# Quantized feed-forward behind retention attention: the down product ahead of the transposes of q and k, its finish in the same step, and the maximum of h in halves

## The chip, the cores and the metric

The kernel runs on one core of one Trainium2 chip. The metric is device time in microseconds (us); lower is better. The engines are called as in the profile: PE (TensorE, matrix products), DVE (VectorE), ACT (ScalarE), POOL (GpSimd) and SP (SyncE, which here only issues DMA).

## The reference

Sixteen sequences of 512 tokens with 512 features go through one layer. The first half is causal retention attention with 16 heads of 32, without softmax, with xpos rotation and a decay per head; the second is a feed-forward block whose weights are ternary and whose inputs are rounded to 8 bit per token.

```python
x = x + retention(layernorm(x), ctx, ctx)      # q from x; k and v from ctx

def act_quant(x):                              # per token
    scale = 127.0 / clip(max(abs(x)), 1e-5)
    return clip(round(x * scale), -128, 127) / scale

def ffn(x):                                    # x: layernorm(x), 512 -> 2048 -> 512
    gate = silu(act_quant(x) @ ternary(w_gate).T)
    up   = act_quant(x) @ ternary(w_up).T
    h    = gate * up
    return act_quant(h) @ ternary(w_down).T

x = x + ffn(layernorm(x))
```

## The kernel before

The 8192 tokens are 64 tiles of 128 tokens, four to a sequence (chunks 0 to 3). Every engine runs its own program, written by hand; semaphores tie them together. In step `s` the feed-forward works on tile `s` and the attention on tile `n = s + 3` (`LAG`). Steps -4 to -1 (`early_step`) also prepare the weights. Steps 0 to `FIRST - 1` are written out, then a hardware loop (`Fori`, lines 82 to 84) runs bodies of 8 steps, and the rest is written out again. SP's program is written out in full.

In a step PE issues, in this order, `gate(s, 0)` (L858, 8 matmuls of 512 columns), `scores(n)` (L817), `up(s, 0)` (L867), `gate(s, 1)`, `state(n)` (L830, not in chunk 3), `attend(n)` (L842, and L848 but in chunk 0), `up(s, 1)`, `transpose_attn(n)` (L804), `transpose_qk(n + 1)` (L793 for q, L797 for k) and `down(s - 1)` (L881, 16 matmuls). Attention has four PSUM banks, `at_ps`: `scores` writes all of them; afterwards bank 0 takes first the output of `attend` and then that of `down` (`dn_ps`), bank 1 the transposed attention output, banks 2 and 3 the transposed q and k. `scores` therefore waits for the copies out of all banks, among them `y_done`, the mark of `finish` (L644), which reads `dn_ps`. The gate and up outputs, `gu_ps`, hold half of the 2048 columns each: `gate(s, 1)` overwrites what `silu(s, 0)` (L442) reads.

On DVE, `product(s, 0)` and `product(s, 1)` (L617) make h, `max_h` (L622) takes the largest magnitude of all 2048 columns, and `scale_h` (L629, L632, L634) turns it into the factor for ACT. `finish(s - 2)` is the first thing that DVE does in step `s`. On ACT, `round_h` (L447) and `convert_h` (L454) round h; both belong to the step after the one that made h, and stand around `silu(s, 0)` there. `copy_qk` (L401) takes the transposed q and k out of PSUM for the next `scores`. A DMA (L275) transposes the rounded h into `hqT`, which `down` reads.

Lines of the profile are those of the kernel before; the changed kernel's are up to 11 higher (L881 is L892 there, L622 is L624, L644 is L654).

## Time and profile before

| | before |
|---|---|
| median of 3 runs (lowest to highest) | 1065.2 us (1063.36 to 1067.57) |
| the profiled execution: its own time | 1065.28 us |
| its span in the trace | 1063.5 us |
| PE busy | 988.8 us, 93% of the span |
| DVE busy | 848.7 us, 80% |
| ACT busy | 693.1 us, 65% |
| POOL busy | 624.1 us, 59% |
| share of PE in the chain that ended last | 85% |

The span runs from the first to the last instruction; the execution's own time is 1.8 us longer. Matmuls overlap, and the profile models their ends, so the length of a piece of PE's work is best read as the distance from its first row to the first row of the next piece. Steps 2 to 59 begin at 110.57 to 977.67 us, and step 60, the last with attention in it, at 993.09 us.

### The profile page before, as it was taken

The numbers are of one execution on the slowest core, as the hardware profiler recorded it, in microseconds if no ns is written. First come the engines' busy times: TensorE is split into PE (matmuls) and PEld (weight loads), VectorE is DVE, ScalarE is ACT, GpSimd is POOL, SyncE is SP. The second block draws the span as 40 slices with busy tenths as digits, with TensorE's granted clock in tenths as the row PEclk, the third lists the DMA queues.
The fourth block names the chain that finished last, engine by engine and source line by source line (L and its number), as shares of the span: only waits on it lengthen the run. The fifth ranks groups of instructions, "written<-read, shape, count | busy, mean of one in ns | idle before, by whom it ended". The sixth has DMA issues, their size and how long they took to land.

```text
span 1063.5 us, 27580 instructions
## 1 busy us (share of the span) xinstructions
PE 988.8 (93%) x11014; PEld 557.4 (52%) x11014; DVE 848.7 (80%) x1312; ACT 693.1 (65%) x670; POOL 624.1 (59%) x903
## 2 busy tenths in 40 slices
PE   2557999999999999999999999999999999999985
PEld 2434555555555555555555555555555555555532
DVE  4887878897888878888888888788888888888752
ACT  5785666766676667666666666676666766666552
POOL 4766556765665566566655665576557656666200
PEclk9988999999999999999999999999999999999999
DMA  9922344434443444343434443444444434442223
GB/s 365 382 55 55 85 97 104 100 92 92 102 94 88 105 91 101 88 107 92 102 86 100 100 96 90 100 98 97 91 100 96 101 90 100 96 100 51 61 64 70
DMA packets 201282, 111.34 MB, mean 105 GB/s; under 512 B 171344, under 2 KB 171344, under 8 KB 200144
## 3 DMA queue, kind: packets, MB, share of 16 engines
q1 hardware_dynamic: 201168, 109.61, 41.2%
q8 instruction: 98, 1.61, 0.6%
q14 instruction: 16, 0.13, 0.0%
HBM read 50.86 MB, written 16.78 MB: 64 GB/s over the span
## 4 chain that ended last, share of the span: by engine, by line
PE 85%; DVE 8%; DMA 3%; ACT 2%; issue 2%; SPq 0%; DVEq 0%; ACTq 0%
PE gu_ps L867 21%; PE gu_ps L858 19%; PE at_ps L881 19%; PE at_ps L817 7%; PE at_ps L842 5%; PE at_ps L848 4%; PE at_ps L793 3%; PE at_ps L797 2%; PE at_ps L804 2%; DVE pmax L622 2%; PE at_ps L830 2%; DMA ffn<-in_w_gate_t 1%; DMA stage_up<-ffn 1%; DVE ffn L617 1%; ACT ffn L467 1%
## 5 line engine op out<-in xcount | busy, mean ns | idle before, releaser
L858 PE MATMUL gu_ps<-wgu,xqT 128*128 128x512 bf16 x1024 | 243.9, 381 | 6.5 <-ACT ffn L442 5.7
L881 PE MATMUL at_ps<-stage_up 128*128 128x512 bf16 x1024 | 234.5, 383 | 13.7 <-DMA stage_up<-ffn 13.7
L867 PE MATMUL gu_ps<-wgu,xqT 128*128 128x512 bf16 x1024 | 244.5, 382 | 0.0
L447 ACT ACTIVATE ffn<-ffn,hqs 128x2048 f32<-128x2048 f32 x64 | 128.2, 2003 | 128.4 <-DVE hqs L634 128.4
L617 DVE TENSOR_TENSOR ffn<-gu_ps,ffn 128x1024 f32<-128x1024 f32 x128 | 155.7, 1217 | 67.9 <-PE gu_ps L867 67.9
L344 POOL TENSOR_TENSOR ve<-mv,eps 128x1 f32<-128x1 f32 x64 | 15.4, 241 | 327.1 <-DVE mv L595 327.1
L442 ACT ACTIVATE ffn<-gu_ps,sgu 128x1024 f32<-128x1024 f32 x128 | 141.7, 1107 | 71.6 <-PE gu_ps L858 59.9
L858 PEld LDWEIGHTS gu_ps<-wgu,xqT 128*128 128x128 bf16 x1024 | 100.1, 98 | 130.2 <-ACT ffn L442 7.2
L881 PEld LDWEIGHTS at_ps<-stage_up 128*128 128x128 bf16 x1024 | 100.6, 99 | 124.2 <-DMA stage_up<-ffn 15.6
L568 DVE TENSOR_TENSOR sm<-at_ps,causal_sb 128x1024 f32<-128x1024 f32 x128 | 148.5, 1199 | 6.3 <-PE at_ps L817 6.2
L867 PEld LDWEIGHTS gu_ps<-wgu,xqT 128*128 128x128 bf16 x1024 | 90.5, 98 | 112.7 <-issue 13.6
L622 DVE TENSOR_REDUCE pmax<-ffn 128x1 f32<-128x2048 f32 x64 | 145.6, 2276 | 0.1
L401 ACT ACTIVATE qkT<-at_ps 128x1024 f32<-128x1024 f32 x64 | 65.6, 1025 | 103.6 <-PE at_ps L797 103.6
L454 ACT ACTIVATE ffn<-ffn 128x2048 bf16<-128x2048 f32 x64 | 121.5, 1898 | 0.0
L600 DVE TENSOR_REDUCE amax<-xn 128x1 f32<-128x512 f32 x64 | 43.9, 686 | 77.4 <-ACT xn L420 77.3
L355 POOL TENSOR_TENSOR kr<-c_sb,tab 128x512 f32<-128x512 f32 x64 | 81.3, 1271 | 11.7 <-DMA tab<-in_tables 9.9
L817 PE MATMUL at_ps<-qkT 32*128 32x128 f32 x2048 | 79.3, 290 | 7.9 <-ACT qkT L401 3.5
L817 PEld LDWEIGHTS at_ps<-qkT 32*128 32x128 f32 x2048 | 66.6, 192 | 37.8 <-issue 21.0
L359 POOL TENSOR_TENSOR kr<-kr,ktmp 128x512 f32<-128x512 f32 x64 | 83.5, 1304 | 5.0
L356 POOL TENSOR_TENSOR ktmp<-c_sb,tab 128x512 f32<-128x512 f32 x64 | 84.7, 1323 | 0.0
L359 POOL TENSOR_TENSOR qr<-qr,qtmp 128x512 f32<-128x512 f32 x63 | 80.9, 1284 | 4.9
L355 POOL TENSOR_TENSOR qr<-xn,tab 128x512 f32<-128x512 f32 x63 | 81.9, 1300 | 1.2 <-ACT xn L413 0.9
(77 smaller groups left out, 1369.3 us busy)
## 6 DMA issues: line engine op xcount, KB each, us to landing
x_sb<-in_x SPq DMA_DIRECT2D x64, 256.0 KB, 2.6
c_sb<-in_ctx SPq DMA_DIRECT2D x64, 256.0 KB, 2.8
out<-ffn SPq DMA_DIRECT2D x64, 256.0 KB, 2.1
tab<-in_tables SPq DMA_DIRECT2D x8, 512.0 KB, 12.0
ffn<-in_w_gate_t SPq DMA_DIRECT2D x4, 1024.0 KB, 11.7
stage_up<-in_w_up_t SPq DMA_DIRECT2D x4, 1024.0 KB, 18.7
ffn<-in_w_down_t SPq DMA_DIRECT2D x4, 1024.0 KB, 8.1
xqT<-xq SPq DMA_TRANSPOSE x64, 2.4
```

The lines of the kernel that those rows point to most:

```text
L355: g.tensor_tensor(dst, src, tab[:, cos, c, :], ALU.mult).then_inc(products, 1)
L359: g.tensor_tensor(dst, dst, tmp, ALU.add).then_inc(rotated, 1)
L442: a.activation(gs[:, half, :], gu_ps[:, 0, :], ACT.Silu, scale=sgu[:, t.k % 4, 0:1]).then_inc(silu_done, 1)
L447: a.activation(pr[:, t.k % 2, :], pr[:, t.k % 2, :], ACT.Copy, scale=hqs[:, t.k % 2:t.k % 2 + 1], bias=MAGIC).then_inc(h_rounded, 1)
L454: a.activation(hq[:, :], pr[:, t.k % 2, :], ACT.Copy, bias=-MAGIC).then_inc(hq_done, 1)
L568: v.tensor_tensor(sm[:, 2 * pair:2 * pair + 2, :], at_ps[:, 2 * pair:2 * pair + 2, :], causal_sb[:, :, :], ALU.mult).then_inc(masked, 1)
L617: v.tensor_tensor(pr[:, t.k % 2, 1024 * half:1024 * (half + 1)], gu_ps[:, 1, :], gs[:, half, :], ALU.mult).then_inc(prod_done, 1)
L622: v.tensor_reduce(pmax[:, :], pr[:, t.k % 2, :], AX.X, ALU.max, apply_absolute_value=True).then_inc(pmax_done, 1)
L817: done = mm(at_ps[:, j, cols], kT[r, cols], qT[r, cols], start=True, stop=True)
L858: last = mm(gu_ps[:, 0, 512 * c:512 * (c + 1)], xqT[:, t.k % 4, k, :], wg[:, k, 1024 * half + 512 * c:1024 * half + 512 * (c + 1)], start= ...
L867: last = mm(gu_ps[:, 1, 512 * c:512 * (c + 1)], xqT[:, t.k % 4, k, :], wu[:, k, 1024 * half + 512 * c:1024 * half + 512 * (c + 1)], start= ...
L881: last = mm(dn_ps, hqT[:, t.k % 2, k, :], wd[:, k, :], start=(k == 0), stop=(k == KB - 1))
```

## The change

- PE issues `down(s - 1)` between `transpose_attn(n)` and `transpose_qk(n + 1)`.
- DVE issues `finish(s - 1)` at the end of step `s`, behind `residual(n)`, instead of in the next step. The program ends one step earlier for that.
- `max_h` works on the halves of h, the first ahead of `product(s, 1)` and the second behind it. A new instruction, `floor_h`, scales the first half's maximum and bounds it from below; `scale_h` then scales the second half's and takes the larger one. `residual(n)` moves behind `scale_h`.
- ACT issues `round_h(s)` in the step that made h, ahead of `copy_qk(n + 1)`, and `convert_h(s)` behind it; `ln2_apply` moves ahead of `silu(s, 1)`, and `convert_x` ahead of `round_h`.
- SP stores the output at the end of the step, and orders its loads anew. `FIRST` is 3, so the loop has 7 bodies instead of 6.

```diff
-FIRST = 4
+FIRST = 3
...
-                if t.exists():
-                    round_h(t)
                 if s.exists():
                     silu(s, 0)
-                if t.exists():
-                    convert_h(t)
                 if (n + 1).exists():
                     ln1_apply(n + 1)
+                if (n - 1).exists():
+                    ln2_apply(n - 1)
                 if s.exists():
                     silu(s, 1)
-                if (n - 1).exists():
-                    ln2_apply(n - 1)
                 if n.exists():
                     copy_attn(n)
                 if (n - 1).exists():
                     round_x(n - 1)
+                    convert_x(n - 1)
+                if s.exists():
+                    round_h(s)
                 if (n + 1).exists():
                     copy_qk(n + 1)
-                if (n - 1).exists():
-                    convert_x(n - 1)
+                if s.exists():
+                    convert_h(s)
...
+            def max_h(t, half):
+
+                wait(dve, prod_done, t.times(2, half + 1))
+                v.tensor_reduce(pmax[:, half:half + 1], pr[:, t.k % 2, 1024 * half:1024 * (half + 1)], AX.X, ALU.max,
                                 apply_absolute_value=True).then_inc(pmax_done, 1)
+
+            def floor_h(t):
+
+                slot = t.k % 4
+                wait(dve, gu_scales, t.times(1, 1))
+                wait(dve, pmax_done, t.times(2, 1))
+                v.tensor_scalar(hfloor[:, :], pmax[:, 0:1], sgu[:, slot, 1:2], 1e-5 / QMAX,
+                                ALU.mult, ALU.max).then_inc(hfloor_done, 1)
...
-                if (s - 2).exists():
-                    finish(s - 2)
...
                 if s.exists():
+                    max_h(s, 0)
+                    floor_h(s)
                     product(s, 1)
+                    max_h(s, 1)
+                    scale_h(s)
                 if n.exists():
                     residual(n)
-                if s.exists():
-                    max_h(s)
-                    scale_h(s)
+                if (s - 1).exists():
+                    finish(s - 1)
...
                 if n.exists():
                     transpose_attn(n)
+                if (s - 1).exists():
+                    down(s - 1)
                 if (n + 1).exists():
                     transpose_qk(n + 1)
-                if (s - 1).exists():
-                    down(s - 1)
```

On PE, around the end of the loop's body, from the `up(s, 1)` of the last step in it (L867): before, `down` (L881) stands last, ahead of the jump back (L83).

```order
L867 MATMUL gu_ps<-wgu,xqT 128x512 x8
L804 MATMUL at_ps<-ident,oT 128x128 x4
L76 REGISTER_ALU x2
L793 MATMUL at_ps<-ident,qr 128x128 x4
L797 MATMUL at_ps<-ident,kr 128x128 x4
L881 MATMUL at_ps<-stage_up 128x512 x16
L83 REGISTER_ALU
L83 COMPARE_AND_BRANCH
```

The same place now: the eight transposes of q and k (now L804 and L808) stand between `down` (now L892) and the jump.

```order
L878 MATMUL gu_ps<-wgu,xqT 128x512 x8
L815 MATMUL at_ps<-ident,oT 128x128 x4
L892 MATMUL at_ps<-stage_up 128x512 x16
L76 REGISTER_ALU x2
L804 MATMUL at_ps<-ident,qr 128x128 x4
L808 MATMUL at_ps<-ident,kr 128x128 x4
L83 REGISTER_ALU
L83 COMPARE_AND_BRANCH
```

So between the jump's place and the last long matmuls there are now eight short ones, and the transposes of q and k end right ahead of the next `gate(s, 0)`.

On ACT, inside the loop, from the copy of the attention output (`oT`) to the first `silu` of the next step: before, `copy_qk` (L401, `qkT`) comes ahead of `round_h` (L447), and `convert_h` (L454) behind the `silu` (L442).

```order
L406 ACTIVATE oT<-at_ps 128x512
L425 ACTIVATE xn<-xn,aqs 128x512
L401 ACTIVATE qkT<-at_ps 128x1024
L76 REGISTER_ALU
L432 ACTIVATE xq<-xn 128x512
L447 ACTIVATE ffn<-ffn,hqs 128x2048
L76 REGISTER_ALU
L442 ACTIVATE ffn<-gu_ps,sgu 128x1024
L454 ACTIVATE ffn<-ffn 128x2048
```

The same stretch now, with `copy_qk` as L403, `round_h` as L449 and `convert_h` as L456:

```order
L408 ACTIVATE oT<-at_ps 128x512
L427 ACTIVATE xn<-xn,aqs 128x512
L76 REGISTER_ALU
L434 ACTIVATE xq<-xn 128x512
L449 ACTIVATE ffn<-ffn,hqs 128x2048
L403 ACTIVATE qkT<-at_ps 128x1024
L456 ACTIVATE ffn<-ffn 128x2048
L76 REGISTER_ALU
L444 ACTIVATE ffn<-gu_ps,sgu 128x1024
```

Both the copy of q and k and the next `silu` now stand behind work on this step's h: the copy behind one pass over 2048 columns, the `silu` behind two.

On DVE, in the first step behind the loop, from the last instruction of `scale_x` (L605) to `finish` (L644): before, the residual (L584, `x`) and one maximum over all of h stand behind the second product (L617), and `finish` behind everything.

```order
L605 RECIPROCAL aqs<-astep 128x1
L617 TENSOR_TENSOR ffn<-gu_ps,ffn 128x1024
L584 TENSOR_TENSOR x<-at_ps,x_sb 128x512
L622 TENSOR_REDUCE pmax<-ffn 128x1
L629 TENSOR_SCALAR hstep<-pmax,sgu 128x1
L632 RECIPROCAL hinv<-hstep 128x1
L634 TENSOR_SCALAR hqs<-hinv,sgu 128x1
L589 BN_STATS bn<-x 128x6
L637 TENSOR_SCALAR so<-hstep,wdq 128x1
L595 BN_AGGR mv<-bn 128x2
L644 SCALAR_TENSOR_TENSOR ffn<-at_ps,so,x 128x512
```

The same place now:

```order
L606 RECIPROCAL aqs<-astep 128x1
L624 TENSOR_REDUCE pmax<-ffn 128x1
L632 TENSOR_SCALAR hfloor<-pmax,sgu 128x1
L618 TENSOR_TENSOR ffn<-gu_ps,ffn 128x1024
L624 TENSOR_REDUCE pmax<-ffn 128x1
L639 TENSOR_SCALAR hstep<-pmax,sgu,hfloor 128x1
L642 RECIPROCAL hinv<-hstep 128x1
L644 TENSOR_SCALAR hqs<-hinv,sgu 128x1
L585 TENSOR_TENSOR x<-at_ps,x_sb 128x512
L654 SCALAR_TENSOR_TENSOR ffn<-at_ps,so,x 128x512
```

The first half's maximum and `floor_h` (L632) stand ahead of the second product, only half a maximum behind it, and the residual and `finish` (now of the step's own `down`) behind the factor for ACT.

## Rows read from the trace of the kernel before

**Rows 1.** Stretches (us from the span's start): busy time of each engine, granted clock.
```profile
110.57:993.09 882.52, 876.98 (x10009) 494.28 (x10008) 734.22 (x1144) 589.74 (x580) 554.96 (x808) 1.00 0.41 95
```

**Rows 2.** Timeline of PE, steps 32 to 35: start, us, instructions merged.
```profile
567.56 1.89 PE L858 MATMUL gu_ps<-wgu,xqT 128*128 128x512 bf16 x8
...
582.69 1.89 PE L858 MATMUL gu_ps<-wgu,xqT 128*128 128x512 bf16 x8
...
592.34 0.60 PE L804 MATMUL at_ps<-ident,oT 128*128 128x128 f32 x4
...
593.84 3.62 PE L881 MATMUL at_ps<-stage_up 128*128 128x512 bf16 x16
597.29 1.89 PE L858 MATMUL gu_ps<-wgu,xqT 128*128 128x512 bf16 x8
599.11 1.17 PE L817 MATMUL at_ps<-qkT 32*128 32x128 f32 x32
...
601.95 1.89 PE L858 MATMUL gu_ps<-wgu,xqT 128*128 128x512 bf16 x8
...
607.82 0.60 PE L804 MATMUL at_ps<-ident,oT 128*128 128x128 f32 x4
...
609.13 3.62 PE L881 MATMUL at_ps<-stage_up 128*128 128x512 bf16 x16
612.58 1.89 PE L858 MATMUL gu_ps<-wgu,xqT 128*128 128x512 bf16 x8
614.52 1.17 PE L817 MATMUL at_ps<-qkT 32*128 32x128 f32 x32
```

**Rows 3.** Timeline of DVE and POOL: the `finish` and the rotated q.
```profile
613.66 0.72 DVE L644 SCALAR_TENSOR_TENSOR ffn<-at_ps,so,x 128x512 f32<-128x512 f32 x1
...
591.51 1.27 POOL L359 TENSOR_TENSOR qr<-qr,qtmp 128x512 f32<-128x512 f32 x1
```

**Rows 4.** Timeline of DVE and ACT behind `up(s, 1)` of step 34.
```profile
608.02 1.23 DVE L617 TENSOR_TENSOR ffn<-gu_ps,ffn 128x1024 f32<-128x1024 f32 x1 [1.23 <-PE gu_ps L867]
...
609.76 2.27 DVE L622 TENSOR_REDUCE pmax<-ffn 128x1 f32<-128x2048 f32 x1
...
609.39 1.03 ACT L401 ACTIVATE qkT<-at_ps 128x1024 f32<-128x1024 f32 x1 [1.84 <-PE at_ps L797]
...
612.84 2.00 ACT L447 ACTIVATE ffn<-ffn,hqs 128x2048 f32<-128x2048 f32 x1 [1.91 <-DVE hqs L634]
614.75 1.09 ACT L442 ACTIVATE ffn<-gu_ps,sgu 128x1024 f32<-128x1024 f32 x1
615.75 1.90 ACT L454 ACTIVATE ffn<-ffn 128x2048 bf16<-128x2048 f32 x1
```

**Rows 5.** Timeline of DVE in step 33 (chunk 0 in the attention).
```profile
591.25 0.69 DVE L600 TENSOR_REDUCE amax<-xn 128x1 f32<-128x512 f32 x1 [1.13 <-ACT xn L420]
```

**Rows 6.** Line 83, the jump on PE's sequencer: ns min/median/max, first and last start.
```profile
L83 PEldq COMPARE_BRANCH  x6: 83/3508/3713, 259.0 to 868.5; - x6
```

**Rows 7.** Timeline of PE at the first jump back.
```profile
259.06 3.62 PE L881 MATMUL at_ps<-stage_up 128*128 128x512 bf16 x16
263.00 1.90 PE L858 MATMUL gu_ps<-wgu,xqT 128*128 128x512 bf16 x8 [0.33 <-issue]
...
266.12 0.73 PE L817 MATMUL at_ps<-qkT 32*128 32x128 f32 x17 [0.52 <-issue]
```

**Rows 8.** Timeline of PE: the transposes at the ends of steps 0 and 1.
```profile
89.19 0.60 PE L804 MATMUL at_ps<-ident,oT 128*128 128x128 f32 x4
...
105.80 0.60 PE L804 MATMUL at_ps<-ident,oT 128*128 128x128 f32 x4
```

**Rows 9.** Timeline of PE: steps 60 to 64.
```profile
1003.45 0.60 PE L804 MATMUL at_ps<-ident,oT 128*128 128x128 f32 x4
...
1040.59 1.89 PE L867 MATMUL gu_ps<-wgu,xqT 128*128 128x512 bf16 x8
...
1055.19 4.91 PE L881 MATMUL at_ps<-stage_up 128*128 128x512 bf16 x16 [5.93 <-DMA stage_up<-ffn]
```

More of the change, by code:

```diff
@@ L76, in wait, with steps @@
     eng.wait_ge(sem, value)
-def steps(eng, one, end=NT + 2):
+def steps(eng, one, end=NT + 1):
     for s in range(-LAG - 1, FIRST):
@@ L277, in step @@
             def step(s):
-                n, t = s + LAG, s - 2
+                n, t = s + LAG, s - 1
+                if t.exists():
+                    transpose_h(t)
+                if n.exists() and (n + 4).exists():
+                    load_ctx(n + 4)
+                if (n - 1).exists():
+                    transpose_xq(n - 1)
+                if n.exists() and (n + 4).exists():
+                    load_x(n + 4)
                 if t.exists():
@@ L281, in step @@
                     sp.dma_start(out_tiles[t.times(1, 0)], yb[:, t.k % 2, :]).then_inc(out_stored[t.k % 2], 16)
-                if (s - 1).exists():
-                    transpose_h(s - 1)
-                if n.exists() and (n + 4).exists():
-                    load_ctx(n + 4)
-                    load_x(n + 4)
-                if (n - 1).exists():
-                    transpose_xq(n - 1)
             first = [Tile(None, c) for c in range(CH)]
@@ L311, in _ @@
             load_ctx_and_tables(first[3])
-            for s in range(-LAG - 1, NT + 2):
+            for s in range(-LAG - 1, NT + 1):
                 step(Tile(None, s))
@@ L618, in product @@
                                 ALU.mult).then_inc(prod_done, 1)
-            def max_h(t):
-                wait(dve, prod_done, t.times(2, 2))
-                v.tensor_reduce(pmax[:, :], pr[:, t.k % 2, :], AX.X, ALU.max,
+            def max_h(t, half):
+                wait(dve, prod_done, t.times(2, half + 1))
+                v.tensor_reduce(pmax[:, half:half + 1], pr[:, t.k % 2, 1024 * half:1024 * (half + 1)], AX.X, ALU.max,
                                 apply_absolute_value=True).then_inc(pmax_done, 1)
+            def floor_h(t):
[4 more added lines that the diff above has]
+                                ALU.mult, ALU.max).then_inc(hfloor_done, 1)
             def scale_h(t):
                 slot, b = t.k % 4, t.k % 2
-                wait(dve, gu_scales, t.times(1, 1))
-                wait(dve, pmax_done, t.times(1, 1))
-                v.tensor_scalar(hstep[:, :], pmax[:, :], sgu[:, slot, 1:2], 1e-5 / QMAX,
+                wait(dve, hfloor_done, t.times(1, 1))
+                wait(dve, pmax_done, t.times(2, 2))
+                v.tensor_scalar(hstep[:, :], pmax[:, 1:2], sgu[:, slot, 1:2], hfloor[:, :],
                                 ALU.mult, ALU.max).then_inc(hstep_done, 1)
```

10 lines of the change are left out of this document (5 added, 5 removed).

## The prediction

> **What bounds the kernel now.** I first read the busy times by stretch. Over steps 2 to 59, 882.52 us, PE is busy for 876.98 us at the full granted clock, 1.00, the upper of its two levels (2.4 GHz) [rows 1]. The kernel there is PE's list of matmuls plus the little that PE waits, so the timeline of PE, step by step, tells what can be won. I call the start of `transpose_attn`, where `up(s, 1)` has ended, T. A step whose attention is in chunk 1 has no wait: 612.58 - 597.29 = 15.29 us [rows 2]. In it `scores` start 1.82 us after the gate, and the second gate 2.84 after them; behind T come 1.31 us of transposes (three equal groups, 0.44 each) and 3.45 us of `down`. The step before it, chunk 0, has less attention and takes 597.29 - 582.69 = 14.60 us; its transposes take 593.84 - 592.34 = 1.50 instead of 1.31, since POOL's rotated q ends at 592.78, later than the transposes of q could start [rows 2, 3]. In chunk 3 a step takes 582.69 - 567.56 = 15.13 us. In chunks 2, 3 and 0 the `scores` mostly start 1.94 us after the gate, 0.12 late: `finish` ends at 613.66 + 0.72 = 614.38, and `scores` start at 614.52 [rows 2, 3].
>
> The third loss is the loop's jump. PE's sequencer spends up to 3.71 us, median 3.51, on it; the 83 ns are those of the jump that isn't taken [rows 6]. It comes to it about 16 matmuls ahead of execution: the first of these jumps starts at 259.0 us, as a `down` starts (259.06) [rows 6, 7]. So 3.45 us of `down` hide nearly all of it. There the next gate starts 263.00 - 259.06 = 3.94 us after `down`, 0.49 late, and the following `scores` come in two pieces with 0.52 us of idle between [rows 7].
>
> **The change, term by term.** *Steps without waits.* `finish(s - 1)` now follows `down(s - 1)` by about 4.1 us after T (0.44 + 3.45, and 0.2 to reach DVE as below), and is done at T + 4.9; `scores` need it at T + 6.6. The wait is gone. The transposes of q stand 3.45 us later, behind POOL's end in every chunk, so chunk 0 loses its 0.19 as well. PE's work stays the same: transposes, `down` and transposes in another order. Chunks 1 and 2 then cost 15.29, chunk 3 15.13 - 0.12 = 15.01, chunk 0 14.60 - 0.12 - 0.19 = 14.29. With 15, 15, 14 and 14 such steps: 458.7 + 210.1 + 200.1 = 868.9 us, 13.6 less than 882.5.
>
> *What must hold for that: ACT.* The copy of q and k was covered by `down`, 3.45 us, and the gate. Now only the gate, 1.82 us, lies between the transposes and `scores`, and ACT has `round_h` ahead of the copy and `convert_h` behind it. From T (607.82 in step 34): the second product starts at + 0.20 and takes 1.23 [rows 2, 4]. The half maximum is not in the trace; it lies between the 0.69 us of 512 columns (L600) and the 2.27 us of 2048 [rows 4, 5]. A line through both gives 1.22, which I take, since such passes grow with their columns. Three small instructions follow, 0.81 us from the maximum's end (612.03) to `round_h` (612.84) [rows 4]. So `round_h` starts at T + 0.20 + 1.23 + 0.04 + 1.22 + 0.81 = T + 3.50, takes 2.00, and the copy (1.03) starts 0.09 before its end, as `silu` does [rows 4]: it ends at T + 6.44. PE takes it up 0.06 to 0.14 later (0.14 is the way from `finish` to `scores` above): T + 6.50 to 6.58. PE itself arrives at T + 1.31 + 3.45 + 1.82 = T + 6.58. Next, `convert_h` ends at T + 8.25 (1.90 less the overlap) and `silu(s + 1, 0)` (1.09) at T + 9.25; `gate(s + 1, 1)` may start at T + 9.31 to 9.39, while PE gets there at T + 6.58 + 2.84 = T + 9.42. Both waits just close. The margin is 0 to 0.1 us, and every 0.1 us beyond it costs 58 x 0.1 = 5.8 us.
>
> *DVE.* Ahead of the second product there are now a half maximum and `floor_h`, 1.22 + 0.3. In chunk 0, the shortest step, DVE idled 1.13 us for `xn` [rows 5]; that goes, as ACT now makes `xn` ahead of `silu(s, 1)`, and `finish` (0.72) leaves the head of the step: 1.85 against 1.52, so the product is not late; without this cover it would be by up to 1.5 us in 14 steps, 20 us.
>
> *DMA.* In the last step `down` started 12.87 us after T [rows 9], with everything up to `hqT` between. Less 1.05 for the half maximum and plus 0.94 for the copy that now stands inside, `hqT` is there at T + 12.8; `down` has its turn at T + 14.29 + 0.44 = 14.7 in the shortest step, 1.9 us later. If SP took that up, `down` would wait. The store of the output, the loads and the transposing of x moved past one another on SP serve later steps. All these I cost at nothing.
>
> *The jump.* Ahead of it stand now eight short transposes, 0.87 us, and the last eight matmuls of `down`, 1.73: 2.60 us of cover instead of 3.45. The lateness at the five taken jumps was 0.49 in the row shown, the largest; the five lie between 0.04 and that, 0.30 on average, so a jump now costs 0.30 + 0.85 = 1.15. With seven bodies six are taken: 6.9 us. The split `scores` of the loop's first step I cost at nothing: they broke at the same matmul at every jump, so the break belongs to a place in the program, and the loop begins one step earlier now; if it stays, up to 6 x 0.52 = 3 us. Steps 2 to 59 then take 868.9 + 6.9 = 875.8, a gain of 6.7.
>
> *The start.* From the transposes of step 0 to those of step 1 PE took 105.80 - 89.19 = 16.61 us, 1.3 us more than a chunk 1 step [rows 2, 8]. The new chain makes `scores` of step 1 wait some 3.3 us (no `down` yet covers `round_h`), and frees about as much behind it, where DVE had the whole maximum and the transposes stood ahead of `down`. I take a gain of 1.0, between 2.4 and a loss of 1.
>
> *The end.* Without attention the steps were bound by the chain up to `hqT`: from T of step 60 to that of step 63 it took 1040.59 + 1.73 - 1003.45 = 38.87 us [rows 9]. Without a copy between, `convert_h` now ends at T + 7.3, `silu` at T + 8.3, and the two products of PE behind it (2 x 1.73) bring the next T at + 11.8: 35.4 for three, a gain of 3.5. The last `down` started 1055.19 - 1042.32 = 12.87 after its T; with half a maximum there instead of a whole one, 1.05 earlier [rows 4, 5, 9]. Step 60 wins 0.1.
>
> **Sum.** 6.7 + 1.0 + 3.5 + 1.1 + 0.1 = 12.4. The profiled execution's own time is 1065.28, 0.1 from the median of 1065.2: 1065.3 - 12.4 = **1053 us**.
>
> **The rivals.** *ACT becomes the bound.* For it: margins of 0 to 0.1 us, on a chain of eight instructions across three engines, repeated in each step. Against it: nearly every link stands in a row. The chain's lateness beyond the margin comes 58 times. At 0.2 us the gain is gone (11.6 us, 1065); from 0.3 us on the change is slower by more than 0.5%, for instance 0.37 us: 1053 + 21.5 = 1074.5. If half a maximum cost as much as the whole one, 1.05 us more, it would be 1053 + 58 x 1.0 = 1111. This is the rival on the slower side.
>
> *The jump is laid bare.* If the sequencer, held by the waits of the transposes of q and k, comes to the jump only when they are through, it costs its full 3.5 + 0.26 us: 6 x 3.8 = 22.6 instead of 6.9, and 1053 + 15.7 = 1069. For it: two of the sequencer's own instructions stand ahead of those transposes. Against it: they stood there before and the lead was 16 matmuls all the same [rows 6, 7]. The Trainium skill, "Runtime: NRT & Kernel Launch", section "Instruction fetch mechanics", says that a taken branch to a place outside the two pages held forces a fetch of that page before execution goes on. By that rule alone each jump is paid in full; the trace agrees with a fetch of this length, but shows it hidden behind what was queued, 3.45 of some 3.8 us.
>
> *Changing between kinds of matmul costs PE.* PE now goes from fp32 transposes to bf16 and back once more per step. The step from bf16 gates to `scores` takes 1.82 where eight gate matmuls alone take 8 x 0.216 = 1.73: 0.09; from `up(s, 1)` to the transposes nothing shows. At 0.09: 58 x 0.09 = 5.2, and 1058. I take nothing, from the nearer row.
>
> **Chances.** The forecast 0.52; the kinds of matmul 0.12 (faster still); ACT as the bound 0.24, of which 0.06 stays faster, 0.08 ends within 0.5% and 0.10 is slower; the jump 0.12, within 0.5%. A measurement of this kernel tells about 0.5%, 5.3 us, from no change. Faster: 0.52 + 0.12 + 0.06 = 0.70; the same: 0.20; slower: 0.10. The likeliest case by itself lies in 1048 to 1058: 1.4 and 2 us of the start, 3 of the split `scores`, 0.3 us per jump either way. The range for all cases goes from 1047 to 1069: below, jumps hidden as before (6 x 0.85 = 5.1 less); above, the jump laid bare, and with it an ACT chain late by up to 0.27 us in each step.
>
> **What would show it.** In the profile after: chunk 1 steps of about 15.3 us and chunk 0 steps of 14.3; no wait of `scores` for `finish`; `round_h` 3.5 us after T, and the copy of q and k directly behind it; `scores` 6.6 us and `gate(s, 1)` 9.4 us after T, with waits for ACT near nothing; six steps longer by about 1.2 us, each at its first gate; three steps of 11.8 us at the end. Wrong it would be if `scores` or `gate(s, 1)` name ACT as what they waited for in most steps, if the jumps cost 3 us or more, or if `down` waits for `hqT`.

## The result, and the profile after

The changed kernel takes 1059.18 us (median of 5 runs, 1056.51 to 1059.66); the kernel before took 1065.72 us beside it (5 runs, 1063.36 to 1067.97). The ratio is 0.993, its 95% interval 0.9908 to 0.9952. That is 6.5 us faster, where 12.4 were forecast: inside the range, 6 us above the predicted 1053. The profiled execution took 1059.56 us itself, 5.7 less than that of before.

Line numbers have moved: `gate` is L869, `up` L878, `scores` L828, `state` L841, `attend` L853 and L859, `transpose_attn` L815, `transpose_qk` L804 and L808, `down` L892; on DVE the product is L618, the maximum L624, the masks L569, `ln1_stats` L533, `finish` L654; on ACT `round_h` is L449, the copy of q and k L403, `convert_h` L456, `silu` L444.

Steps 2 to 59, the stretch of [rows 1], with busy time of PE, PEld, DVE, ACT and POOL, granted clock, DMA share and GB/s:

```profile
110.38:990.18 879.80, 871.40 (x10010) 495.12 (x10008) 706.74 (x1261) 584.37 (x581) 555.00 (x808) 1.00 0.41 96
```

It is 879.80 us where it was 882.52: 2.7 won, not 6.7. PE now idles for 8.4 us in it. In the steady steps it does not idle at all. This is the timeline of PE for one step in chunk 1 (the view ends inside the next gate, hence its x4), and for two later steps, in chunks 3 and 0, to be read against [rows 2]:

```profile
413.84 1.89 PE L869 MATMUL gu_ps<-wgu,xqT 128*128 128x512 bf16 x8
...
429.14 1.03 PE L869 MATMUL gu_ps<-wgu,xqT 128*128 128x512 bf16 x4
...
566.01 1.89 PE L869 MATMUL gu_ps<-wgu,xqT 128*128 128x512 bf16 x8
...
576.25 0.60 PE L815 MATMUL at_ps<-ident,oT 128*128 128x128 f32 x4
576.69 3.62 PE L892 MATMUL at_ps<-stage_up 128*128 128x512 bf16 x16
...
581.01 1.89 PE L869 MATMUL gu_ps<-wgu,xqT 128*128 128x512 bf16 x8
582.83 1.17 PE L828 MATMUL at_ps<-qkT 32*128 32x128 f32 x32
...
585.68 1.89 PE L869 MATMUL gu_ps<-wgu,xqT 128*128 128x512 bf16 x8
...
595.30 1.89 PE L869 MATMUL gu_ps<-wgu,xqT 128*128 128x512 bf16 x8
```

Chunk 1 takes 429.14 - 413.84 = 15.30 us, chunk 3 takes 581.01 - 566.01 = 15.00, chunk 0 takes 595.30 - 581.01 = 14.29. These are the predicted 15.29, 15.01 and 14.29. `scores` start 1.82 us after the gate, T + 6.58 with T = 576.25, and the second gate T + 9.43; no row carries a wait.

DVE and ACT behind the same T, which answer to [rows 4]:

```profile
577.71 1.22 DVE L624 TENSOR_REDUCE pmax<-ffn 128x1 f32<-128x1024 f32 x1
...
580.40 0.75 DVE L654 SCALAR_TENSOR_TENSOR ffn<-at_ps,so,x 128x512 f32<-128x512 f32 x1
```

```profile
579.80 2.00 ACT L449 ACTIVATE ffn<-ffn,hqs 128x2048 f32<-128x2048 f32 x1 [3.20 <-DVE hqs L644]
581.71 1.00 ACT L403 ACTIVATE qkT<-at_ps 128x1024 f32<-128x1024 f32 x1
582.61 1.90 ACT L456 ACTIVATE ffn<-ffn 128x2048 bf16<-128x2048 f32 x1
584.41 1.10 ACT L444 ACTIVATE ffn<-gu_ps,sgu 128x1024 f32<-128x1024 f32 x1
```

The half maximum takes 1.22 us, as taken from the line through 512 and 2048 columns; `round_h` starts at T + 3.55 (forecast 3.50), the copy of q and k directly behind it ends at T + 6.46 (6.44), and `silu` at T + 9.26 (9.25).

The 2.7 us instead of 6.7 come from the loop's jump. PE and DVE at the first jump back, to be read with [rows 7]:

```profile
246.79 1.90 PE L869 MATMUL gu_ps<-wgu,xqT 128*128 128x512 bf16 x8 [0.80 <-issue]
...
253.28 0.46 PE L841 MATMUL at_ps<-c_sb,kr 128*32 128x32 f32 x32
254.41 1.08 PE L853 MATMUL at_ps<-sm,c_sb 128*32 128x128 f32 x32 [0.67 <-DVE sm L569]
```

```profile
246.73 0.17 DVE L596 BATCH_NORM_AGGREGATE mv<-bn 128x2 f32<-128x6 f32 x1
250.25 0.69 DVE L533 BATCH_NORM_STATS2 bn<-x_sb 128x6 f32<-128x512 f32 x1 [3.35 <-issue]
...
253.13 1.23 DVE L569 TENSOR_TENSOR sm<-at_ps,causal_sb 128x1024 f32<-128x1024 f32 x1 [0.73 <-issue]
```

PE's first gate is 0.96 us late (0.80 of it is shown as "issue", which is idle time without a semaphore in it). That was forecast at 1.15. But then DVE, too, stands still for 3.35 us behind its own jump. The masks come late, and PE's `attend` starts 1.13 us after `state`, where it is 0.27 in the steady steps. In the list of all waits (us, times, longest) this is the row

```profile
DVE bn L533 <- issue: 19.7, 6, 3.5
```

six times in the program, 3.3 us each: the six taken jumps. In the kernel before, the next instruction in DVE's program, one of its sequencer's, came 0.26 to 0.29 us after the jump; here it comes 2.97 to 3.52 us after it. Over the six jumps PE's first gate is late by 0.96, 0.81, 0.71, 1.08, 1.21 and 0.71, 5.5 us together, and the step that begins there is longer than 15.30 by 0.84, 0.98, 1.08, 1.09, 0.61 and 0.23, 4.8 us. That makes 10.3, where 6.9 were forecast, all of them for PE's gate.

At the end, which answers to [rows 9], timeline of PE and the clock granted in the last stretch:

```profile
1000.42 0.60 PE L815 MATMUL at_ps<-ident,oT 128*128 128x128 f32 x4
...
1036.45 3.62 PE L892 MATMUL at_ps<-stage_up 128*128 128x512 bf16 x16
1048.32 6.04 PE L892 MATMUL at_ps<-stage_up 128*128 128x512 bf16 x16 [8.26 <-DMA stage_up<-ffn]
```

```profile
1043.00:1053.30 10.30, 4.98 (x12) 1.80 (x13) 0.00 (x0) 0.93 (x1) 0.00 (x0) 0.50 0.28 51
```

From T of step 60 to T of step 63 it is now 36.0 us (38.87 before, 35.4 forecast). The last `down` starts 1048.32 - 1036.45 = 11.87 us after its T, as forecast (12.87 - 1.05 = 11.8), but takes 6.04 us instead of 4.91. PE idled 8.26 us ahead of it, not 5.93, and most of it ran at a granted clock of 0.50, the lower level (1.2 GHz).

### The profile page after: what moved, and what is told of

Its sections match the earlier page's. It is cut to its first block, busy times and chain, and to the rows that moved or that the text cites. A ratio compares the mean times of both kernels' runs of the same rounds, so it can differ in the third digit from the quotient of the medians.

```text
span 1057.7 us, 27901 instructions
## 1 busy us (share of the span) xinstructions
PE 982.5 (93%) x11014; PEld 558.0 (53%) x11014; DVE 823.9 (78%) x1440; ACT 687.5 (65%) x670; POOL 624.0 (59%) x903
## 4 chain that ended last, share of the span: by engine, by line
PE 83%; DVE 8%; issue 5%; ACT 3%; DMA 1%; SPq 0%; DVEq 0%; ACTq 0%
PE gu_ps L878 21%; PE at_ps L892 19%; PE gu_ps L869 18%; PE at_ps L828 6%; PE at_ps L853 6%; PE at_ps L859 4%; PE at_ps L815 3%; PE at_ps L804 2%; PE at_ps L808 2%; DVE sm L569 2%; PE at_ps L841 1%; DMA ffn<-in_w_gate_t 1%; DVE wgu L685 1%; ACT ffn L469 1%; ACT ffn L449 1%
## 5 line engine op out<-in xcount | busy, mean ns | idle before, releaser
L449 ACT ACTIVATE ffn<-ffn,hqs 128x2048 f32<-128x2048 f32 x64 | 128.3, 2004 | 206.9 <-DVE hqs L644 206.9
L869 PE MATMUL gu_ps<-wgu,xqT 128*128 128x512 bf16 x1024 | 244.1, 382 | 10.7 <-ACT ffn L444 6.2
L878 PE MATMUL gu_ps<-wgu,xqT 128*128 128x512 bf16 x1024 | 244.7, 382 | 0.0
L892 PE MATMUL at_ps<-stage_up 128*128 128x512 bf16 x1024 | 233.9, 382 | 8.3 <-DMA stage_up<-ffn 8.3
L618 DVE TENSOR_TENSOR ffn<-gu_ps,ffn 128x1024 f32<-128x1024 f32 x128 | 156.1, 1219 | 60.3 <-PE gu_ps L878 49.8
L569 DVE TENSOR_TENSOR sm<-at_ps,causal_sb 128x1024 f32<-128x1024 f32 x128 | 150.9, 1217 | 65.9 <-PE at_ps L828 62.9
L444 ACT ACTIVATE ffn<-gu_ps,sgu 128x1024 f32<-128x1024 f32 x128 | 142.0, 1109 | 58.1 <-PE gu_ps L869 54.8
L869 PEld LDWEIGHTS gu_ps<-wgu,xqT 128*128 128x128 bf16 x1024 | 99.8, 98 | 121.8 <-ACT ffn L444 19.5
L892 PEld LDWEIGHTS at_ps<-stage_up 128*128 128x128 bf16 x1024 | 100.7, 98 | 117.7 <-DMA stage_up<-ffn 9.4
L624 DVE TENSOR_REDUCE pmax<-ffn 128x1 f32<-128x1024 f32 x128 | 154.9, 1210 | 2.3
L878 PEld LDWEIGHTS gu_ps<-wgu,xqT 128*128 128x128 bf16 x1024 | 90.5, 98 | 112.3 <-issue 13.5
L456 ACT ACTIVATE ffn<-ffn 128x2048 bf16<-128x2048 f32 x64 | 121.6, 1900 | 0.1
L828 PE MATMUL at_ps<-qkT 32*128 32x128 f32 x2048 | 76.9, 288 | 7.0 <-ACT qkT L403 6.8
L828 PEld LDWEIGHTS at_ps<-qkT 32*128 32x128 f32 x2048 | 64.5, 190 | 34.4 <-ACT qkT L403 21.7
L358 POOL TENSOR_TENSOR qtmp<-xn,tab 128x512 f32<-128x512 f32 x63 | 81.1, 1287 | 0.0
L853 PE MATMUL at_ps<-sm,c_sb 128*32 128x128 f32 x2048 | 73.3, 284 | 4.5 <-DVE sm L569 4.5
```

The source lines that it names most:

```text
L358: g.tensor_tensor(pairs(tmp), pairs(src)[:, :, ::-1], pairs(tab[:, sin, c, :]), ALU.mult).then_inc(products, 1)
L444: a.activation(gs[:, half, :], gu_ps[:, 0, :], ACT.Silu, scale=sgu[:, t.k % 4, 0:1]).then_inc(silu_done, 1)
L449: a.activation(pr[:, t.k % 2, :], pr[:, t.k % 2, :], ACT.Copy, scale=hqs[:, t.k % 2:t.k % 2 + 1], bias=MAGIC).then_inc(h_rounded, 1)
L569: v.tensor_tensor(sm[:, 2 * pair:2 * pair + 2, :], at_ps[:, 2 * pair:2 * pair + 2, :], causal_sb[:, :, :], ALU.mult).then_inc(masked, 1)
L618: v.tensor_tensor(pr[:, t.k % 2, 1024 * half:1024 * (half + 1)], gu_ps[:, 1, :], gs[:, half, :], ALU.mult).then_inc(prod_done, 1)
L624: v.tensor_reduce(pmax[:, half:half + 1], pr[:, t.k % 2, 1024 * half:1024 * (half + 1)], AX.X, ALU.max, apply_absolute_value=True).then_in ...
```

## The experiments

The theory after reading the two traces: the reordered step does exactly what was computed, and has under 0.1 us of slack against ACT; what is missing is DVE's jump and the clock of the last `down`. The rivals: the steady steps do not give the whole gain and something else slows the loop; DVE's stall has to do with its order of work or with its length alone; the slack is much larger, so that another part of the change gave the gain.

**No jump in the changed kernel.** One loop body of 56 steps instead of seven of 8, so that no jump is taken.

```diff
-BODY = 8
+BODY = 56
```

> The changed kernel with a loop body of 56 steps instead of 8, so that it runs once and no jump back is taken; nothing else differs. If the six jumps cost what the changed kernel's trace suggests (its first gate behind a jump 0.71 to 1.21 us late, and the state or attend products of the same step late again by 0.25 to 1.1 us, because DVE comes 3.3 us late to its first instruction), the six steps lose about 1.7 us each and their absence gives 10 us: 1049 us. Rival: only PE's own lateness at the first gate belongs to the jump, and the rest is the copy of q and k or the masks being late in that step for another reason: then 5.5 us are gained, 1053.7. If the jumps cost nothing that is not hidden: 1059.

Measured: 1049.04 us (1048.08 to 1049.75), ratio 0.9839 [0.9813, 0.9864]. From the second step's gate to that of step 60 it takes 980.33 - 110.81 = 869.5 us; the forecast for these steps without waits was 868.9. The changed kernel with its jumps took 879.8, so these cost it 10.3 us, just what the two steps around each of them had shown.

**No jump in the kernel before.**

```diff
-BODY = 8
+BODY = 48
```

> The kernel before with a loop body of 48 steps, so that none of its five jumps is taken. In its trace the two steps around each jump are 0.95 to 1.44 us longer than their like (one jump only 0.3), some 5.9 us in all: 1059.5 to 1060. Then the change without any jumps (the first run of this call) is worth 10 to 11 us, and not 6. Rival: the losses around the jumps belong to the order of work and not to the jump: 1065.

Measured: 1061.45 us (1058.31 to 1062.82), ratio 0.9949 [0.9931, 0.9967]. Without jumps on either side the change is worth 1061.45 - 1049.04 = 12.4 us, with them half of that. That this is also the forecast's sum is chance: in the two profiled executions 7.5 us of it lie in steps 2 to 59, and 4.9 between T of step 60 and T of step 63 (41.2 against 36.3 us), where the kernel before had two `down` of 5.31 us instead of 3.62. Steps 2 to 59 take 986.68 - 109.69 = 877.0 us here, so the kernel before paid 882.5 - 877.0 = 5.5 us for five jumps (some 5.9 were expected), the changed one 10.3 for six.

**A shorter body on DVE.** The changed kernel without the small instruction `floor_h`: the second half's maximum is combined with the first half's in `hstep` itself. The lower bound of 1e-5 on the step size of h is left out.

```diff
-                wait(dve, hfloor_done, t.times(1, 1))
...
-                v.tensor_scalar(hstep[:, :], pmax[:, 1:2], sgu[:, slot, 1:2], hfloor[:, :],
-                                ALU.mult, ALU.max).then_inc(hstep_done, 1)
+                v.tensor_scalar(hstep[:, :], pmax[:, 1:2], pmax[:, 0:1], sgu[:, slot, 1:2],
+                                ALU.max, ALU.mult).then_inc(hstep_done, 1)
...
-                    floor_h(s)
```

> The changed kernel with fewer instructions on DVE: floor_h is gone, the larger of the two halves is taken inside the first instruction of scale_h, and with floor_h go its waits. Left out is the lower bound of 1e-5 on the maximum of h, which these inputs never reach. DVE's loop body in the trace goes from 275 instructions to about 251, as the kernel before has 252. Theory: DVE's 3.3 us behind its jump are a fetch of instructions, needed since the body grew; with a body as short as before they are gone, the masks are in time, and the steps behind the jumps lose only PE's own 0.9 us: 6 x 0.8 = 5 us less, 1054. Rival: DVE is late behind the jump because its instructions compete with PE's fetch, or because finish moved to the end of the body: then the 3.3 us stay and the time is 1059 (0.3 us a step of DVE less changes nothing).

Measured: 1055.17 us (1053.45 to 1055.46), ratio 0.9894 [0.9868, 0.992]. From one jump to the next DVE now has 251 instructions in the trace (those of its sequencer counted), not 275, and behind the jump it goes on at once:

```profile
247.19 0.70 DVE L533 BATCH_NORM_STATS2 bn<-x_sb 128x6 f32<-128x512 f32 x1 [0.23 <-issue]
```

The steady steps are PE's alone, and 0.2 us less on DVE gives nothing there. The stall, then, goes with this edit of the code; whether by the length of the body, by its place or by the instruction left out, this run does not tell.

**A longer body on DVE, before.** The kernel before, with three waits that are already satisfied in each step.

```diff
                 if (n - 1).exists():
+                    for _ in range(3):
+                        dve.wait_ge(consts_set, 6)
                     scale_x(n - 1)
```

> The kernel before with three more waits per step on DVE, on a semaphore that has long had its value: no work for the engine, 24 instructions more in the loop's body, 276 instead of 252. Theory (length of the body): DVE now comes some 3.3 us late to its first instruction behind each of the five jumps, which is finish there, and scores wait for it: 5 x 2 to 3 us, 1075 to 1080. Rival (the order of work, or competing fetches): nothing happens but 0.2 us per step on an engine with slack, 1065 to 1066.

Measured: 1066.12 us (1064.73 to 1068.27), ratio 0.9997 [0.9983, 1.0011]. The body grew from 252 to 268 instructions in the trace, not to the 276 expected, and DVE goes on 0.26 to 0.29 us after its jump as ever. 268 do not stall where 275 do; a limit between the two is not excluded by this run, but by the next one. The other candidate is the place: the bodies start at instruction 195 (before), 180 (after), 171 (the shorter one) and 203 (the longer one) of DVE's list and end at 447, 455, 422 and 471. Suppose that code is held in pieces of 256 instructions, the size that the Trainium skill, "Advanced Engine Details and Errata", section "ISA Cache", states. With a border somewhere between 180 and 199, only the body of the changed kernel then lies in three pieces (it crosses that border and the next one, 256 later); each of the others lies in two. Pieces of 128 fit as well, with four against at most three, so these places do not show the size.

**The same body, at another place.** The changed kernel, with 60 satisfied waits at the very start of DVE's program; in the trace they are 29 instructions.

```diff
-            dve.wait_ge(consts_set, 6)
+            for _ in range(60):
+                dve.wait_ge(consts_set, 6)
             ln1_stats(Tile(None, 0))
```

> The changed kernel, with 60 waits that are already satisfied at the very start of DVE's program, so that the same loop body lies about 30 instructions later in it. Theory (place): DVE's code is held in blocks of 256 instructions, two at a time, and a body stalls behind its jump where it touches three blocks. The body of 275 instructions began at instruction 180 of DVE's list and ended at 455; begun at about 210 it ends at about 485 and touches two blocks. Then DVE's first instruction behind its jump comes 0.2 to 0.3 us later instead of 3.0 to 3.5, the masks of the following step are not late, each jump costs PE 0.9 instead of 1.7 us, and the time is 1059.2 - 6 x 0.8 = 1054.4 us, ratio 0.989. Rival (length): a body of 275 instructions is too long wherever it lies; the 3.0 to 3.5 us stay, and the time is 1059, ratio 0.993.

Measured: 1055.62 us (1054.51 to 1056.09), ratio 0.9889 [0.987, 0.9907]. The same 275 instructions now run from 209 to 484, and the stall is gone; timelines of DVE and of PE at the first jump:

```profile
247.93 0.69 DVE L533 BATCH_NORM_STATS2 bn<-x_sb 128x6 f32<-128x512 f32 x1 [0.24 <-issue]
...
250.82 1.23 DVE L569 TENSOR_TENSOR sm<-at_ps,causal_sb 128x1024 f32<-128x1024 f32 x1 [1.84 <-PE at_ps L829]
```

```profile
247.67 1.90 PE L870 MATMUL gu_ps<-wgu,xqT 128*128 128x512 bf16 x8 [0.89 <-issue]
...
254.16 0.46 PE L842 MATMUL at_ps<-c_sb,kr 128*32 128x32 f32 x32
254.46 1.08 PE L854 MATMUL at_ps<-sm,c_sb 128*32 128x128 f32 x32
```

`attend` follows `state` after 0.30 us. The wait of 1.84 us for the masks is the cover that DVE has behind its jump; of 3.1 us of additional stall it leaves some 1.3, and up to 1.1 of these reached PE. The six gates behind a jump are late by 1.05, 1.05, 0.88, 1.09, 1.13 and 1.03, on average 1.04, and steps 2 to 59 take 987.30 - 111.15 = 876.15 us, where the prediction had 875.8. Place, not length and not order, is the cause.

That the stall is a fetch of code is to be seen in a DMA queue that carries instructions. Its rows in the changed kernel and in this one (packets, MB, share of the DMA engines' time):

```profile
q14 instruction: 42, 0.34, 0.1%
q14 instruction: 13, 0.11, 0.0%
```

A packet has some 8 KB. From the first jump to the second the changed kernel has five of them, the shifted one none. The first starts 1.5 us behind the jump, inside the stall; ahead of the fourth and of the fifth DVE runs 129 and 126 instructions. By this, DVE's code comes in pieces of about 128 instructions rather than 256 (an estimate from these counts).

**One maximum instead of two halves.** The changed kernel with this part undone.

```diff
...
-                    max_h(s, 0)
-                    floor_h(s)
                     product(s, 1)
-                    max_h(s, 1)
+                    max_h(s)
                     scale_h(s)
```

> The changed kernel with one part undone: one maximum over all 2048 columns behind the second product, in place of two halves (and without the floor between). Theory (the chain over DVE and ACT has 0 to 0.1 us of slack against PE): the maximum ends 2.27 - 1.22 = 1.05 us later, and so does all behind it; scores start at T + 7.5 to 7.6 instead of T + 6.58, every step of 2 to 59 is about 1.0 us longer, the jumps are hidden in that wait (6 x 0.9 to 1.7 less), and the last four steps are 1.05 longer each: 1059 + 58 - 5 to 10 + 4 = 1107 to 1112 us, ratio about 1.04. Rival (PE alone sets the step, and the chain has slack of a microsecond or more): the steps stay 15.3 us and the time is 1058 to 1063, ratio 0.993 to 0.998.

Measured: 1116.23 us (1112.44 to 1118.07), ratio 1.0454 [1.0427, 1.0482]. The list of waits and the timeline of PE name what was computed, at the place where it was computed:

```profile
PE at_ps L817 <- ACT qkT L403: 56.3, 60, 4.3
```

```profile
624.08 1.89 PE L858 MATMUL gu_ps<-wgu,xqT 128*128 128x512 bf16 x8
626.83 1.17 PE L817 MATMUL at_ps<-qkT 32*128 32x128 f32 x32 [0.86 <-ACT qkT L403]
```

`scores` start 2.75 us after the gate instead of 1.82, 0.93 late: 1.05 less a slack of 0.1. In other steps they are 2.83 after it, 1.01 late. Of the 57 us more than with halves, 47 lie in steps 2 to 59 (926.8; the jumps vanish in the wait but for 0.2 to 0.5 us each), 7 behind them and 2.6 ahead of them. The time is 4 us above the expected range; these last two make nearly 10 together, where I had put 4.

**One small instruction more on ACT.** The changed kernel with one body, plus an instruction of one column between `round_h` and the copy of q and k.

```diff
                 if s.exists():
                     round_h(s)
+                    a.activation(silu_tried[:, :], eps[:, :], ACT.Copy)
                 if (n + 1).exists():
                     copy_qk(n + 1)
```

> The changed kernel with one body of 56 steps (no jump taken; 1049.0 us without the addition), plus one ACT instruction of one column between round_h and copy_qk. Such an instruction shows 0.20 us on ACT, 0.11 of it beyond the overlap with its neighbour. Theory (slack of 0 to 0.1 us at scores and at the second gate): scores and the second gate name ACT as what they waited for in most steps, steps are 0.1 to 0.2 us longer, and the time is 1049 + 58 x 0.1 to 0.2 = 1055 to 1061 us, ratio 0.990 to 0.996. Rival (slack of 0.2 us or more): no wait, steps as without the addition, and 1049 us, ratio 0.984.

Measured: 1051.17 us (1049.85 to 1051.74), ratio 0.9852 [0.9834, 0.9871]: not told from 1049.04 by these intervals, and neither case as expected. The timeline does tell it. ACT and PE of one step:

```profile
573.98 2.00 ACT L449 ACTIVATE ffn<-ffn,hqs 128x2048 f32<-128x2048 f32 x1 [3.28 <-DVE hqs L645]
575.89 0.19 ACT L518 ACTIVATE silu_tried<-eps 128x1 f32<-128x1 f32 x1
575.98 1.00 ACT L403 ACTIVATE qkT<-at_ps 128x1024 f32<-128x1024 f32 x1
```

```profile
575.20 1.89 PE L870 MATMUL gu_ps<-wgu,xqT 128*128 128x512 bf16 x8
577.03 1.17 PE L829 MATMUL at_ps<-qkT 32*128 32x128 f32 x32
```

The copy comes 0.09 us later (the instruction takes 0.19, and 0.10 of it overlaps), `scores` start 1.83 to 1.84 after the gate instead of 1.82, and each step is 0.01 to 0.02 longer. So the slack is 0.07 to 0.08 us, inside the predicted 0 to 0.1, and the added 0.09 just used it up; my price of 0.1 to 0.2 us for the instruction was too high.

**The copy of q and k ahead of the rounding.** One body, ACT's order undone.

```diff
+                if (n + 1).exists():
+                    copy_qk(n + 1)
                 if s.exists():
                     round_h(s)
-                if (n + 1).exists():
-                    copy_qk(n + 1)
```

> The changed kernel with one body of 56 steps (1049.0 us) and one part undone: ACT copies q and k ahead of the rounding of h, not behind it. Theory (the chain hqs, round_h, convert_h, silu has 0.08 us of slack at the second gate, and the transposes now end late): the transposes of q and k end at T + 4.76, the copy at T + 5.8, round_h starts there instead of at T + 3.55, and silu ends at T + 10.6; the second gate, due at T + 9.43, waits about 1.2 to 1.3 us in each step: 1049 + 57 x 1.25 = 1117 to 1123 us, ratio about 1.05. Rival (only the order of down and transposes and the halves matter): no wait at the second gate, and 1049 us, ratio 0.984.

Measured: 1138.19 us (1136.57 to 1138.47), ratio 1.0666 [1.0648, 1.0684]. The wait stands at the second gate, as expected; the list of waits:

```profile
PE gu_ps L869 <- ACT ffn L444: 87.4, 64, 2.3
```

It costs 1.52 us in each step (chunk 1 takes 16.82), not 1.25: the copy starts at T + 5.01 instead of the assumed 4.8, and `convert_h` no longer overlaps with the end of `round_h`.

**Down ahead, alone.** The kernel before, with one body, and only the order of `down` and of the transposes of q and k changed.

```diff
+                if (s - 1).exists():
+                    down(s - 1)
                 if (n + 1).exists():
                     transpose_qk(n + 1)
-                if (s - 1).exists():
-                    down(s - 1)
```

> The kernel before with one body of 48 steps (1061.5 us) and one part of the change done alone: down ahead of the transposes of q and k; finish, the maximum and ACT's order as before. Theory (the parts need one another): the transposes of q no longer meet POOL, which gives 0.19 in 14 steps, 2.7 us; but the whole maximum with the old order on ACT puts the copy of q and k ahead of round_h, which then ends about T + 8.4, silu at T + 9.4 and finish at T + 6.8, so that scores and the second gate wait 0.1 to 0.3 us in most steps: 1060 to 1074 us, ratio 0.993 to 1.006, no gain. Rival (moving down is what gives the gain): 15.0 to 15.3 us in each step and 1050 to 1053 us, ratio 0.985.

Measured: 1105.52 us (1104.78 to 1110.6), ratio 1.0376 [1.0346, 1.0407], 44 us slower than the same kernel without this edit. That it gains nothing was expected; the place was not, and neither was the size, 31 us above the expected range:

```profile
PE at_ps L881 <- DMA stage_up<-ffn: 52.0, 44, 5.8
```

```profile
606.76 1.02 ACT L401 ACTIVATE qkT<-at_ps 128x1024 f32<-128x1024 f32 x1 [5.64 <-PE at_ps L797]
...
608.20 2.00 ACT L447 ACTIVATE ffn<-ffn,hqs 128x2048 f32<-128x2048 f32 x1
...
611.10 1.91 ACT L454 ACTIVATE ffn<-ffn 128x2048 bf16<-128x2048 f32 x1
```

ACT waits 5.64 us for the transposes, with `round_h` queued behind the copy, and `convert_h` behind `silu`. With T = 600.72 the rounding starts at T + 7.5, where the changed kernel has T + 3.55, and `convert_h` at T + 10.4 instead of T + 6.4; `hqT` lands later by as much, and `down`, which has its turn earlier, waits for it. I had named `scores` and the second gate. The parts of the change are one edit: `down` ahead without the rest loses more than three times what the whole wins.

**Finish in the next step again.** The changed kernel with one body, `finish(s - 2)` back at the head of DVE's step.

```diff
-def steps(eng, one, end=NT + 1):
+def steps(eng, one, end=NT + 2):
...
+                if (s - 2).exists():
+                    finish(s - 2)
                 if (n + 2).exists():
                     ln1_stats(n + 2)
...
-                if (s - 1).exists():
-                    finish(s - 1)
```

> The changed kernel with one body of 56 steps (1049.0 us) and one part undone: finish stands at the head of DVE's next step again, behind the statistics of ln2. Theory (it is down that now ends earlier, 0.87 us ahead of the gate, which freed scores from finish, not its place on DVE): finish ends at about T + 5.8 instead of T + 4.9, scores need it at T + 6.58 less 0.14, nothing waits, the steps stay 15.3 and 14.3 us, and the time is 1049, ratio 0.984; the statistics of ln2, 0.75 earlier, serve nobody sooner. Rival (finish in the same step is what took the 0.12 us away): scores start 0.1 us late in three of four steps, and the time is 1053 to 1055, ratio 0.989.

Measured: 1049.74 us (1047.66 to 1051.93), ratio 0.9849 [0.9832, 0.9865], the same as 1049.04. `finish` ends at T + 5.81 in

```profile
604.53 0.72 DVE L654 SCALAR_TENSOR_TENSOR ffn<-at_ps,so,x 128x512 f32<-128x512 f32 x1
```

with T = 599.44, and `scores` start 1.82 us after the gate. So it was not the place of `finish` that took away the 0.12 us of most steps; what remains of the change for it is that `down` now ends 0.87 us ahead of the gate.

**PE kept busy ahead of the last down.** One body, plus 32 matmuls on gate weights between the last two `down`; their result is not used.

```diff
+                if s.i is None and s.k == NT:
+                    t = s - 1
+                    wait(pe, silu_done, t.times(2, 2))
+                    for c in range(4):
+                        for k in range(8):
+                            mm(gu_ps[:, 0, 512 * (c % 2):512 * (c % 2 + 1)], xqT[:, t.k % 4, k % GR, :],
+                               wg[:, k % GR, 512 * (c % 2):512 * (c % 2 + 1)], start=(k == 0), stop=(k == 7))
                 if (s - 1).exists():
                     down(s - 1)
```

> The changed kernel with one body of 56 steps (1049.0 us), and PE doing 32 matmuls on gate weights, whose result is not used, between the last two down products, where it idled 8.26 us. Theory (the granted clock fell to half while PE idled, and the last down, which took 5.85 instead of 3.45 us, paid for it): with PE busy up to 1.4 us before hqT lands, the last down takes 3.5 to 3.8 us, and the time is 1049.0 - 2.2 = 1046.8 us, ratio 0.982. Rival (the last down is slow for another reason, the late weights of its second half or the DMA): it takes 5.8 us again, and 1049.0 us. If the extra matmuls were to hold hqT back, or DMA, it would start later than 11.9 us after T of its step.

Measured: 1046.08 us (1045.96 to 1047.67), ratio 0.981 [0.9793, 0.9826]; the fastest version of all, 21 us below the kernel before. The timeline of PE and the stretch of the last `down`, granted clock 1.00, the upper level (2.4 GHz):

```profile
1028.75 7.07 PE L942 MATMUL gu_ps<-wgu,xqT 128*128 128x512 bf16 x32
1037.17 3.63 PE L892 MATMUL at_ps<-stage_up 128*128 128x512 bf16 x16 [1.35 <-DMA stage_up<-ffn]
```

```profile
1037.17:1040.80 3.63, 3.63 (x16) 1.48 (x16) 0.00 (x0) 0.00 (x0) 0.00 (x0) 1.00 0.00 0
```

`hqT` is not held back (11.87 us after T as before), and the last `down` takes 3.63 us instead of 5.85 in the same kernel without these matmuls: 2.2 us.

## Why the prediction was right, and where it was not

The sum had five terms, 6.7 + 1.0 + 3.5 + 1.1 + 0.1 = 12.4; the profiled executions differ by 5.7.

**The steady step: right.** 15.30, 15.00 and 14.29 against 15.29, 15.01 and 14.29; without jumps 869.5 against 868.9 us. The margin "of 0 to 0.1 us" is 0.07 to 0.08. That PE pays for changing between fp32 transposes and bf16 matmuls did not come true: nothing of 0.09 shows. ACT as the bound did not either, but it stands 0.08 us off, and the two runs that undid one part (the half maximum, ACT's order) are 57 and 89 us slower for it.

**The jump: the step that failed.** The term was "a jump now costs 0.30 + 0.85 = 1.15", 6.9 us for six. For PE alone it is good (0.91; 1.04 where DVE does not stall). What it lacked is DVE's own jump. The part on DVE counted only the durations of the added instructions, and its list of things that I "cost at nothing" has no sequencer in it; yet the added code moved the body across a place where the jump back has to wait 3.0 to 3.5 us. Of each 3.3 us DVE's waiting for the masks hides most; PE is late by 0.8 on average, 4.8 us in six jumps. Moved by 29 instructions, the same kernel comes to 876.15 us for steps 2 to 59, 0.4 from the forecast 875.8.

**"The jump is laid bare" as a rival** was priced for PE and did not happen there. The rule that stood beside it, of the Trainium skill, "Runtime: NRT & Kernel Launch", section "Instruction fetch mechanics", is about any engine with a loop, though: a taken branch out of the two pages of code held has to fetch the page first. By that rule a body that lies in three of them stalls at each jump; the trace agrees on DVE with a stall by place, 3.35 us where the body of 275 instructions begins at 180, and 0.24 where it begins at 209. The 256 instructions of such a page of code, which the Trainium skill, "Advanced Engine Details and Errata", section "ISA Cache", states, fit the five bodies, but the packets of some 8 KB, 126 to 129 instructions apart, speak for smaller pieces on DVE, and there the measurement decides. I weighed this rule for one engine and did not ask it of the others.

**The split of `scores`: right.** It was costed at nothing, since it "belongs to a place in the program"; at none of the six jumps are `scores` in two pieces. That this is for the reason given, no run shows.

**The start: the change as forecast, the execution not.** Step 1 became 0.7 shorter (20.07 to 19.35 us), and `scores` of that step wait 3.31 us as the prediction had it. Step 0 began 0.3 later, and took 17.08 us after and 16.83 before, at a granted clock that differs between executions of any version; windows of step 0 in the changed kernel and in the version with the busy end, whose code is the same there:

```profile
73.90:91.00 17.10, 14.87 (x142) 8.11 (x140) 13.61 (x18) 10.28 (x10) 12.68 (x16) 0.81 0.12 32
```

```profile
74.18:90.16 15.98, 13.62 (x142) 7.31 (x141) 13.58 (x18) 10.28 (x10) 12.66 (x15) 0.88 0.11 34
```

The same work takes 17.1 and 16.0 us at a mean clock of 0.81 and 0.88; so the profiled execution has 0.2 us of the forecast 1.0. That the clock rises earlier or later in one version than in another is not shown.

**The end: right on its mechanism, 0.6 short, and one term not won.** Three steps took 36.0 us, 12.0 each against 11.8: the forecast let `silu` end at T + 8.3 and the second gate follow at once, and it comes 0.2 later. Of the 2.8 us won here up to 1.7 are luck of the execution before, which had one slow `down` in this stretch, at a mean granted clock of 0.68; the changed kernel has none:

```profile
1030.26 5.31 PE L881 MATMUL at_ps<-stage_up 128*128 128x512 bf16 x16 [2.12 <-DMA stage_up<-ffn]
```

The 1.05 us of the last `down` came at its start, and 1.13 went at its duration: I took "1.05 earlier" for 1.05 us won, with [rows 9] showing 4.91 us for sixteen matmuls that take 3.45 elsewhere. That duration is no constant. Behind 8.26 us of idle time it was 6.04, 5.85, 6.41 and 5.27 us in four runs; with the unchanged end of the kernel before it was 4.91, 6.49 and 6.57 behind 5.93, 5.72 and 6.92. Of these the run with `finish` in the next step, and the kernel before with one body:

```profile
1037.23 5.27 PE L892 MATMUL at_ps<-stage_up 128*128 128x512 bf16 x16 [8.26 <-DMA stage_up<-ffn]
1051.09 6.57 PE L881 MATMUL at_ps<-stage_up 128*128 128x512 bf16 x16 [6.92 <-DMA stage_up<-ffn]
```

So it is not shown that the longer idle time took the gain back. What is shown is that PE kept busy ahead of it brings the last `down` to 3.63 us.

**DMA: right.** `down` never waits for `hqT` in steps 2 to 59 of the changed kernel. With `down` ahead, and neither the halves nor ACT's new order, it waits 44 times. In the two runs that undid the halves alone, or the place of `round_h` and the copy alone, it does not, though their steps are 1.0 and 1.5 us longer; which part this margin needs is not shown.

Together: 12.4 less 4.0 (jumps 3.4, steady steps 0.6), 0.8 of the start, 0.7 of the three last steps and 1.2 of the last `down`, is 5.7. That 1059 lies inside the range is in part luck: it is above the likeliest case, 1048 to 1058, and the range went higher for PE's jump laid bare and a late ACT chain, neither of which came. Nor is the 876.15 of the shifted run as exact as it looks: six jumps took 6.2 us there and not 6.9, and the rest 869.9 and not 868.9.

What stays open: why PE's gate is 0.91 late on average with DVE stalled and 1.04 without; and where the borders lie in DVE's code, how far apart they are and how many pieces are held. Under either size only an interval, 180 to 199, can be given for one border.

## What to carry to other kernels

An edit to a loop's body changes the code as well as the work: look at the first instruction behind the jump on each engine, before and after, and ask of each what its waiting can cover there. A chain across engines that closes within 0.1 us can be forecast from single rows, but then its parts are one edit, and a part done alone can cost several times the gain. A duration behind an idle stretch, read from one trace, is not a constant: here the same product took 4.9 to 6.6 us from run to run, more scatter than the 1.1 us that was to be won. Work without use in that gap brought it to 3.63.
